# Retention attention in chunks of 512 tokens: pairs inside halves of 256 and a state update for each half

### Which function is being tuned?

```python
# layer 0: causal softmax attention (d_k 128), layer norm, two-of-eight low-rank experts, layer norm
x = _layernorm(x + _L0_attn_ref(x, ...))
x = _layernorm(x + _L0_ffn_ref(x, ...))
# layer 1: the attention that is changed, T = 4096, 1024 columns
Q = X @ W_Q
K = X @ W_K
V = X @ W_V
A = jnp.einsum('btc,bsc->bts', Q, K)
A = A * D                     # D[t,s] = 0.99 ** (t - s) for t >= s, otherwise 0
out = A @ V
out = jnp.swapaxes(out, -2, -1).reshape(B, T, C)
x = _layernorm(x + out)
# last: gate, up and down projections of 3072, with SiLU
x = _layernorm(x + _L1_ffn_ref(x, ...))
```

### What does the change do?

The pair products are kept only inside each half of 256 tokens: columns 512, 384, 256, 128 become 256, 128, 256, 128, in A and in values times pairs. What the first half gives to the second goes through the state. So the state is brought forward twice in a chunk: "T" adds the first two tiles of x2 times values, and ScalarE copies it, unscaled, into a second bf16 buffer Sh; "U" adds the last two tiles, and Sp is copied from that, scaled by the decay of 512 tokens. In "O" the first half of Qm is multiplied by Sp, the second by Sh. The values come first in a chunk (places 0 to 3), T and Q alternate in places 4 to 19, U shares places 20 to 27 with A and O. T is now computed in chunks 0 to 7, U in 0 to 6. Sh lies where a buffer of transposed input was, so the inputs of chunks 5 to 7 share one buffer; the weight loads are ordered anew to match. The tables of places are other numbers.

```diff
@@ -33,12 +33,12 @@
 
 
 R0 = 96
-B_EARLY = (0, 7, 32, 50)
-D_EARLY = (5, 10, 44, 57)
-B_LATE = (-5, 29, 62, 104)
-D_LATE = (28, 62, 102, 152)
-P_EARLY = (1, 2, 7, 10, 24, 32, 42, 45, 47)
-P_LATE = (-14, -12, -5, 15, 21, 24, 52, 53, 59, 92, 93, 98)
+B_EARLY = (-2, 9, 31, 44)
+D_EARLY = (8, 12, 39, 57)
+B_LATE = (-1, 33, 64, 102)
+D_LATE = (28, 61, 95, 150)
+P_EARLY = (0, 2, 8, 13, 24, 30, 37, 39, 43)
+P_LATE = (-14, -12, -7, 15, 21, 24, 49, 52, 61, 94, 95, 98)
 BEGIN = B_EARLY + tuple(R0 + i for i in B_LATE)
 DONE = D_EARLY + tuple(R0 + i for i in D_LATE)
 PLACED = P_EARLY + tuple(R0 + i for i in P_LATE)
@@ -85,23 +85,23 @@
 
 
 
-WO = (-42, -41, -38, -37, -36, -35, -33, -32)
+WO = (-42, -41, -38, -37, -37, -33, -32, -32)
 LN1 = -31
 MID = -21
-BS = (-20, -19, -18, -17, -12, -12, -11, -10)
-LN2 = (-14, -8)
-LN3 = (-27, -21, -15, -12)
+BS = (-20, -19, -18, -17, -12, -12, -11, -8)
+LN2 = (-14, -7)
+LN3 = (-23, -20, -15, -11)
 LN3_0 = tuple(NP + i for i in LN3)
-LN3_H = ((14, 22), (4, 14), (7, 19))
-WO_0 = (32, 32, 34, 35, 36, 38, 38, 41)
-LN1_0 = (38, 45)
-X1_0 = 52
-GATES = 46
-MID_0 = 54
-BS_0 = (55, 56, 56, 67, 73, 73, 75, 78)
-LN2_0 = (70, 82)
-X2_0 = (89, 93)
-M_AT = (50, 51, 53, 54, 55, 56, 57, 59, 60, 68, 72, 73, 74, 75, 78, 81)
+LN3_H = ((14, 24), (5, 17), (6, 20))
+WO_0 = (30, 30, 31, 32, 33, 35, 37, 37)
+LN1_0 = (32, 39)
+X1_0 = 46
+GATES = 41
+MID_0 = 52
+BS_0 = (57, 59, 59, 66, 69, 70, 73, 74)
+LN2_0 = (67, 81)
+X2_0 = (88, 92)
+M_AT = (44, 45, 49, 51, 53, 54, 57, 58, 60, 67, 68, 69, 71, 75, 77, 81)
 
 
 def base(w):
@@ -180,11 +180,12 @@
     n, g = divmod(p - R0, NG)
     if not 0 <= n < NW:
         return keys
-    if g >= 16:
-        return keys + [("VAO"[(g - 16) // 4], n, g % 4)]
-    if g % 2 == 0:
-        return keys + [("Q", n, g // 2)]
-    return keys + ([("T", n - 1, g // 2)] if n else [])
+    if g < 4:
+        return keys + [("V", n, g)]
+    if g >= 20:
+        return keys + [("AO"[(g - 20) // 4], n, g % 4)] + ([("U", n, g - 20)] if n < NW - 1 else [])
+    m = (g - 4) // 2
+    return keys + [("T" if g % 2 else "Q", n, m)]
 
 
 def r_order(end=NP):
@@ -282,7 +283,8 @@
         mid = at(o_mid, KB)
         o_x2 = take(16 * KB)
         x2 = [[at(o_x2 + 8 * KB * i + 2 * KB * j, 2 * KB) for j in range(4)] for i in range(2)]
-        xTw += [at(o_x2 + 8 * KB * i, 8 * KB).rearrange("p (c f) -> p c f", c=8) for i in range(2)] + xTw + xTw
+        xTw += [at(o_x2 + 8 * KB * i, 8 * KB).rearrange("p (c f) -> p c f", c=8) for i in range(2)] + xTw + 3 * [xTw[1]]
+        xTw = xTw[:8]
         o_x2T = take(16 * KB)
         x2T = [at(o_x2T + 8 * KB * i, 8 * KB).rearrange("p (c f) -> p c f", c=8) for i in range(2)]
         a_s = at(o_x2T + 8 * KB, 2 * KB)
@@ -297,6 +299,7 @@
         Vp = [at(o_qm + (8 + i) * KB, KB) for i in range(4)]
         AT = [at(o_qm + (12 + i) * KB, KB) for i in range(4)]
         Sp = at(o_qm + 16 * KB, 8 * KB).rearrange("p (c f) -> p c f", c=8)
+        Sh = at(o_x, 8 * KB).rearrange("p (c f) -> p c f", c=8)
         o_T = take(16 * KB)
         Tst = at(o_T, 16 * KB, F32).rearrange("p (c f) -> p c f", c=8)
         wqT_s = at(o_qm, 16 * KB).rearrange("p (c f) -> p c f", c=8)
...
@@ -572,12 +576,8 @@
                                       start=(ch == 0), stop=(ch == 7))
                 elif kind == "Q":
                     m = key[2]
-                    if m == 0:
-                        if n == 0:
-                            r_ring.wait_emptied(t, *[("X2", i) for i in range(8)])
-                            r_ring.wait_emptied(t, *[("M", i) for i in range(16)])
-                        else:
-                            t.wait_ge(x2T_ld, 64 * n)
+                    if n == 0 and m == 0:
+                        r_ring.wait_emptied(t, *[("M", i) for i in range(16)])
                     for ch in range(NCH):
                         mm = t.matmul(bank[:], M_s[:, ch, 128 * m:128 * (m + 1)],
                                       x2T[n % 2][:, ch, :], start=(ch == 0), stop=(ch == 7))
@@ -585,6 +585,9 @@
                     i = key[2]
                     if n == 0 and i == 0:
                         t.wait_ge(ld_wv1, 16)
+                        r_ring.wait_emptied(t, *[("X2", f) for f in range(8)])
+                    if n and i == 0:
+                        t.wait_ge(x2T_ld, 64 * n)
                     for ch in range(NCH):
                         mm = t.matmul(bank[:], x2T[n % 2][:, ch, 128 * i:128 * (i + 1)],
                                       wv1_s[:, ch, :], start=(ch == 0), stop=(ch == 7))
@@ -592,27 +595,35 @@
                     i = key[2]
                     if i == 0:
                         r_ring.wait_emptied(t, *[("Q", n, m) for m in range(8)])
+                    q1 = 256 * (i // 2 + 1)
                     for m in range(NCH):
-                        mm = t.matmul(bank[:, 128 * i:512], x2T[n % 2][:, m, 128 * i:128 * (i + 1)],
-                                      QmT[:, m, 128 * i:512], start=(m == 0), stop=(m == 7))
+                        mm = t.matmul(bank[:, 128 * i:q1], x2T[n % 2][:, m, 128 * i:128 * (i + 1)],
+                                      QmT[:, m, 128 * i:q1], start=(m == 0), stop=(m == 7))
                 elif kind == "O":
                     c = key[2]
-                    if n:
-                        if c == 0:
+                    if c == 0:
+                        t.wait_ge(sh_sb, 8 * (n + 1))
+                        if n:
                             t.wait_ge(sp_sb, 8 * n)
-                        for ch in range(NCH):
-                            t.matmul(bank[:], Sp[:, ch, 128 * c:128 * (c + 1)], QmT[:, ch, :],
-                                     start=(ch == 0), stop=False)
-                    if c == 0:
                         r_ring.wait_emptied(t, *[(kd, n, i) for kd in "VA" for i in range(4)])
-                    for i in range(4):
-                        mm = t.matmul(bank[:, 128 * i:512], Vp[i][:, 128 * c:128 * (c + 1)],
-                                      AT[i][:, 128 * i:512], start=(n == 0 and i == 0), stop=(i == 3))
+                    for half in range(2):
+                        q0 = 256 * half
+                        state = (Sp, Sh)[half]
+                        if n or half:
+                            for ch in range(NCH):
+                                t.matmul(bank[:, q0:q0 + 256], state[:, ch, 128 * c:128 * (c + 1)],
+                                         QmT[:, ch, q0:q0 + 256], start=(ch == 0), stop=False)
+                        for i in (2 * half, 2 * half + 1):
+                            mm = t.matmul(bank[:, 128 * i:q0 + 256], Vp[i][:, 128 * c:128 * (c + 1)],
+                                          AT[i][:, 128 * i:q0 + 256], start=(n == 0 and i == 0),
+                                          stop=(i % 2 == 1))
                 else:
                     m = key[2]
-                    for i in range(4):
+                    if m == 0:
+                        r_ring.wait_emptied(t, *[("V", n, i) for i in ((0, 1) if kind == "T" else (2, 3))])
+                    for i in ((0, 1) if kind == "T" else (2, 3)):
                         mm = t.matmul(bank[:], x2[n % 2][i][:, 128 * m:128 * (m + 1)], Vp[i],
-                                      start=(i == 0), stop=(i == 3))
+                                      start=(i % 2 == 0), stop=(i % 2 == 1))
                 r_ring.fills(mm, key)
 
             proj_0()
@@ -718,7 +729,7 @@
                 i = j % 2
                 s.wait_ge(ln2_nb, 2 * w + j // 2 + 1)
                 if w >= 2 and j == 0:
-                    r_ring.wait_filled(s, ("T", w - 2, 7))
+                    r_ring.wait_filled(s, ("U", w - 2, 7))
                     s.wait_ge(x2_st, 64 * (w - 1))
                     if w >= 3:
                         s.wait_ge(x2T_ld, 64 * (w - 2))
@@ -766,10 +777,15 @@
                 for key in r_groups(p):
                     group(key)
                 n, g = divmod(p - R0, NG)
-                if 1 <= n < NW and 4 <= g < 20 and g % 2 == 0:
+                if 1 <= n < NW and g < 8:
+                    if g == 0:
+                        r_ring.wait_filled(s, ("O", n - 1, 3))
+                    r_ring.wait_emptied(s, ("U", n - 1, g))
+                    s.activation(Sp[:, g, :], Tst[:, g, :], AF.Copy, scale=G512).then_inc(sp_sb, 1)
+                if 0 <= n < NW and 4 <= g < 20 and g % 2:
                     m = (g - 4) // 2
-                    r_ring.wait_emptied(s, ("T", n - 1, m))
-                    s.activation(Sp[:, m, :], Tst[:, m, :], AF.Copy, scale=G512).then_inc(sp_sb, 1)
+                    r_ring.wait_emptied(s, ("T", n, m))
+                    s.activation(Sh[:, m, :], Tst[:, m, :], AF.Copy).then_inc(sh_sb, 1)
                 if p == GATES + 2:
                     s.wait_ge(gt_dve, 9)
                     s.activation(lrow[:, 40:41], lrow[:, 40:41], AF.Exp).then_inc(gt_exp, 1)
@@ -854,8 +870,9 @@
                 elif kind == "A":
                     i = key[2]
```

(34 more changed lines are left out.)

### What did one profiled run look like?

One profiled execution on the slowest core, in us unless ns is written; L12 is line 12 of the kernel. 1 busy time (PEld: TensorE's weight loads), 2 busy tenths in 40 slices (PEclk: granted clock), 3 DMA queues, 4 the chain that ended last, 5 costly groups with the idle time before them and its releaser, 6 DMA issues.

```text
span 1074.2 us, 15861 instructions; the slowest of 8 cores (1061.2 to 1074.2 us)
## 1 busy us (share of the span) xinstructions
PE 1018.4 (95%) x5190; PEld 482.5 (45%) x5190; DVE 483.9 (45%) x890; ACT 413.3 (38%) x671; POOL 49.0 (5%) x70
## 2 busy tenths in 40 slices
PE   3789979899999999999999999999999999999997
PEld 1444435345444444444544444444444444444443
DVE  0142758495775869574552234233222324322222
ACT  1454455565655555545351132142312323221111
POOL 3002000000000000001302010000000000000000
PEclk8878999999999999999999999999999999999999
DMA  9939684915242943438999965231112111210001
GB/s 189 184 99 148 109 157 65 191 40 139 78 96 86 187 123 89 128 94 134 217 181 191 167 107 127 79 95 52 50 59 79 34 46 40 79 40 1 1 31 68
DMA packets 121634, 109.58 MB, mean 102 GB/s; under 512 B 79699, under 2 KB 96084, under 8 KB 121556
## 3 DMA queue, kind: packets, MB, share of 16 engines
q1 hardware_dynamic: 99684, 69.23, 25.2%
q0 software_dynamic: 21872, 39.34, 22.5%
HBM read 97.56 MB, written 25.17 MB: 114 GB/s over the span
## 4 chain that ended last, share of the span: by engine, by line
PE 84%; DVE 5%; issue 4%; DMA 3%; ACT 2%; SPq 1%; DVEq 0%; ACTq 0%
PE pb L666 31%; PE pb L678 15%; PE pb L582 9%; PE pb L614 4%; PE pb L604 4%; PE pb L589 3%; PE pb L570 3%; PE pb L458 2%; PE pb L470 2%; PE pb L418 2%; DVE st L842 2%; DMA arena<-xT 2%; PE pb L596 2%; PE pb L609 1%; PE pb L540 1%
## 5 line engine op out<-in xcount | busy, mean ns | idle before, releaser
L666 PE MATMUL pb<-arena 128*128 128x512 bf16 x1536 | 332.2, 379 | 0.0
L666 PEld LDWEIGHTS pb<-arena 128*128 128x128 bf16 x1536 | 150.2, 98 | 181.1
L678 PE MATMUL pb<-arena 128*128 128x512 bf16 x768 | 166.4, 379 | 0.0
L1091 DVE SCALAR_TENSOR_TENSOR arena<-pb,arena 128x512 bf16<-128x512 f32 x96 | 65.9, 691 | 222.8 <-PE pb L666 187.2
L815 ACT ACTIVATE arena<-pb 128x512 bf16<-128x512 f32 x96 | 56.5, 597 | 216.4 <-PE pb L666 216.3
L582 PE MATMUL pb<-arena 128*128 128x512 bf16 x512 | 122.1, 382 | 7.9 <-DMA arena<-arena 4.3
L678 PEld LDWEIGHTS pb<-arena 128*128 128x128 bf16 x768 | 75.1, 98 | 90.6
L842 DVE BATCH_NORM_STATS2 st<-arena 128x6 f32<-128x512 f32 x160 | 102.9, 685 | 9.4 <-DVE arena L958 1.9
L758 ACT ACTIVATE arena<-pb 128x512 bf16<-128x512 f32 (+2 forms) x144 | 79.1, 558 | 29.8 <-PE pb L458 22.0
L582 PEld LDWEIGHTS pb<-arena 128*128 128x128 bf16 x512 | 49.8, 98 | 67.4 <-issue 9.7
L1052 DVE TENSOR_TENSOR arena<-arena 128x512 f32<-128x512 f32 (+3 forms) x100 | 65.3, 653 | 22.9 <-ACT arena L758 21.2
(11 more groups left out here) (127 smaller groups left out, 874.9 us busy)
## 6 DMA issues: line engine op xcount, KB each, us to landing
arena<-x SPq DMA_DIRECT2D x7, 2048.0 KB, 9.2
arena<-wgu POOLq DMA_DIRECT2D x23, 512.0 KB, 16.2
x2d<-arena SPq DMA_DIRECT2D x32, 256.0 KB, 2.5
y<-arena SPq DMA_DIRECT2D x15, 512.0 KB, 2.9
arena<-xT POOLq DMA_DIRECT2D x7, 1024.0 KB, 30.6
arena<-wdT POOLq DMA_DIRECT2D x3, 2048.0 KB, 33.9
od<-arena SPq DMA_DIRECT2D x32, 128.0 KB
arena<-od SPq DMA_DIRECT2D x16, 256.0 KB, 5.0
```

Source lines behind the costliest of these rows:

```text
L666: mm = t.matmul(bank[:], wsb[:, ch, :], x3T[q % 2][:, ch, :], start=(ch == 0), stop=(ch == 7))
L678: mm = t.matmul(bank[:], hs[h][:, 128 * j:128 * (j + 1)], wd_blk[h // 8][:, h % 8, 512 * half:512 * (half + 1)], start=(h == 0), stop=(h = ...
L1091: v.scalar_tensor_tensor(hs[h], pb[2 * (h % 4) + 1][:], INV127, hs[h], OP.mult, OP.mult).then_inc(hs_sb, 1)
```

### How long did it take before?

| | us |
|---|---|
| median of 3 runs | 1073.4 (1073.07 to 1074.17) |
| profiled execution, its own time | 1075.78 |
| its span, slowest core (3) | 1074.2 |
| spans of the 8 cores | 1061.2 to 1074.2 |
| TensorE busy | 1018.4 (95%) |
| VectorE busy | 483.9 (45%) |
| ScalarE busy | 413.3 (38%) |

### What happened to the run time?

Change in run time: +3.5%.

The changed kernel takes 1111.0 us (median of 4 runs, 1108.5 to 1112.9), the kernel before 1073.4 us beside it: a ratio of 1.0348, 95% interval 1.0317 to 1.0378. It is 37 us slower, where 9 us faster was forecast. Some executions fall into a slower state of the chip (one of the kernel before took 1243.6 us), so every time and ratio here is of the other, fast executions alone.

The account below looks back on a forecast made before the run. The prediction took TensorE to set the pace from 142 to 577 us. From 1073.4 us it took 12.2 us of matmuls and 3 us of waits at two starts, and added 6 us of new waits: 1064 us, range 1057 to 1071.

Parts of the forecast that it names:

- TensorE's own work: Matmuls of the second attention: 20.4 us removed from pair products and values times pairs, 8.2 us added, net -12.2 us.
- busy 54.4 of 55 us, so TensorE's work counts: From 142 to 577 us TensorE sets the pace, judged from 350 to 405 us, with VectorE busy 40.9 us.
- new waits of 0.8 us per chunk: Where second updates share three banks with short pair groups, TensorE waits anew for VectorE: +6 us in all.
- The term for the two starts: Values first and updates inside chunk 0 shorten two starts that waited 3.2 and 4.3 us: -3 us, an estimate.
- The way to slower that was named: Each chunk's late places become VectorE's, with normalization; TensorE waits 2.5 us per chunk, 20 us in all: 1078 us; slower 0.08.

### Why was the prediction wrong?

**TensorE's own work was right.** The prediction took TensorE's saved and added matmuls, from the durations of their forms, as 12.2 us less. Counted at their undisturbed pace, the stage's matmuls took 408.8 us before and 395.9 us after: 12.9 us less. (The stage is the stretch from the first matmul of the second attention to the first of the gate projection.)

**The main cause: VectorE's queue in its order, with too little of TensorE's work between its turns.** Beyond its matmuls at their undisturbed pace, the stage lost 19.2 us of TensorE's time before and 78.3 us after; waits for VectorE rose from 7.7 to 49.1 us of that. Pair groups, both updates and the outputs pass through three PSUM banks that VectorE empties. VectorE also empties the two banks through which the halves of the first layer's output projection and experts go, and computes the norms' statistics at 0.69 us each. About half of the waits are for each of the two rings. Of the 59.1 us more that the stage lost, 41.4 are put down to VectorE, 7.7 to ScalarE and 6.2 to the clock; whether ScalarE's 64 new copies cost anything by themselves was not tested.

Three runs show that it is VectorE's time. Shortening only the statistics, which the change does not touch, gave 24 us back (1087.1 us). Shortening only both updates' additions gave 20 us (1091.1 us), though VectorE was then busy less than in the kernel before, 272 against 284 us in the stage. Shortening both kinds gave 35 of the 37 us (1075.8 us).

Where the time goes is read from the traces. A chunk has 28 places; the values stood in places 16 to 19, ahead of the pair products in 20 to 23. In chunks 0 to 5 VectorE was busy 94.4 of the 101.3 us of places 16 to 23 before, and 117.0 of 125.3 us after: 93% both times. The change took the four values, 1.7 us each and emptied by ScalarE, and part of the pair products out of these places, and put two-matmul updates into them, each of which VectorE must add at 0.68 us. TensorE's idle time that VectorE ended was 19.8 us in places 16 to 19 and 16.3 us in places 20 to 23, of 42.4 us in all. The values went to places where VectorE has little to do (in places 0 to 7 it is busy 40.7 of 122.3 us, over the eight chunks), and places 16 to 19, which they had left, did not get shorter (72.7 us before, 77.5 us after). The share of this move was not isolated by a run: the state update needs the values of its own chunk first.

**The step that failed: "busy 54.4 of 55 us, so TensorE's work counts".** It does not count one for one. Halving the pairs alone in the kernel before took 20.5 us off TensorE's work, 5.7 us off the stage and 2 us off the time (1074.2 beside 1076.4 us). Adding 13.7 us of pair products back to the changed kernel cost 2 to 3 us (1114.3 against 1111.0 us). The pair groups' long matmuls were time in which VectorE caught up. A TensorE at 99% with VectorE at 74% in the same 55 us was a schedule in balance, not a TensorE limit, and the 74% was an average over places where VectorE was at 93% and places where it was at 42% (0 to 7).

**The term that was mis-sized: new waits of 0.8 us per chunk.** Lost time rose by 59.1 us over eight chunks, 7.4 us per chunk. The prediction set VectorE's 4.1 us of emptying pairs and updates in the last places of a chunk against TensorE's 4.4 us "besides its other work", and left that other work out of the sum. Two statistics instructions alone (1.3 us) are longer than a pair group and an update together (0.61 + 0.43 us at the shorter form), and in one case of the trace 2.4 us of it stood between the update's addition and the masking that TensorE waited for. And only 21.8 of the 54.8 us of idle time that the trace shows in the chunks lie in places 20 to 27, where pairs, outputs and second updates meet; 33.0 us lie in places 0 to 19 (11.6 us before), which the prediction did not look at for new waits.

**The term for the two starts** (3 us taken back from the two waits at the start of the stage) was of the right size: the waits of 3.2 and 4.3 us became 1.4 and 3.8 us, 2.3 us less, for 3 us forecast. The stage also began 9.5 us earlier, which was not in the sum; the new tables of places alone in the old kernel brought 7.4 us of it, and yet made that kernel 7.5 us slower in all (1082.4 us, ratio 1.0070), as the stage then lost 14.0 us more.

**The way to slower that was named** (the late places become VectorE's, its normalization lands there too) had the kind of wait right. It placed it in the late places only, where less than half of the idle time turned out to lie, priced it at 20 us in all and gave it a chance of 0.08.

**Clock.** The granted clock of the stage was 0.978 after and 0.996 before, with six stretches at 0.50, the lower of the two levels (1.2 and 2.4 GHz); ahead of one of them TensorE had been busy 7.3 of 11.4 us. Time lost inside groups, with no wait, rose from 2.8 to 9.0 us. With both updates' additions short it was 1.3 us at a granted clock of 0.999. So in these single profiles about 6 us of the 37 went with the lower clock; that this followed from the waits is likely, as it went when they shrank, but was not tested by itself.

**What the split of the update costs** remains partly open. With one update of four matmuls per group instead of two, the kernel took 1114.4 us, no less than with two: three pair groups then ran through in 2.57 us and TensorE waited for the fourth bank instead. VectorE loses 38 us of work and nothing comes back. That would fit a schedule whose waits only change places, but it was not taken apart further.

The Trainium skill says under "PSUM — Partial Sum Buffer", in "Engine vs sequencer instructions", that VectorE's queue is strict FIFO; the trace agrees: a pair group that TensorE had finished by 493.3 us was masked, in 0.24 us, only at 497.18 us, behind an experts' half, two statistics and two aggregates among others, and TensorE waited with it.

The Trainium skill says under "Perfetto Trace Analysis", in "Matmuls", that independent groups should rotate through PSUM banks so that the emptying of one overlaps the next group's matmuls, and that larger matmuls are more efficient when possible. Rotating through three banks did not hide the emptying here once a group's matmuls (0.43 to 1.0 us) were shorter than VectorE's turn. For TensorE's own pace this case shows no such gain of larger matmuls between 128 and 512 columns (56 and 216 ns from one to the next); what the longer groups gave was time for VectorE.

In "Identifying the Most-Contended Engine" the page "Perfetto Trace Analysis" of the Trainium skill says that matmul busy time is not a good measure of how close TensorE is to its roofline, as matmuls are pipelined. Here busy time fell by 6.0 us where the work fell by 12.9 us, since each gap hides a matmul's tail of some 0.16 us (379 ns of one against 216 ns to the next).

### What carries over to other kernels?

Before TensorE's work is taken out of a tuned stage, lay the emptying engine's whole queue beside it for the places concerned, with everything else that it does there, and not only the instructions that the change adds. Take its busy share over those places and not over a long window: here it was 93% in places 16 to 23 where a window of 55 us showed 74%. Where both engines are close to full, long matmul groups are the other engine's catching-up time. This suggests leaving groups that ScalarE empties in the places where VectorE has its long work, or moving that work with them; neither was tried here. A cheap test ahead of the rewrite is to leave the work out alone: halving the pairs alone was worth 2 us of 20.5, and would have told that the saving could not pay for anything new.

### What did the runs show of the hardware?

Matmuls of 256 and 128 columns with a new weight tile each keep the pace of their columns: eight of 256 took 1.03 us and eight of 128 took 0.61 us from first start to last end, which leaves 108 and 56 ns from one to the next when the last one's 0.27 and 0.22 us are taken off. So shorter matmuls as such cost TensorE little here. VectorE's state addition from PSUM took 0.68 us at 512 columns, its masking 0.42 us at 256 and 0.27 us at 128 columns: half of the columns saves less than half of the time, which may be one more reason why VectorE did not keep up with pair groups that became half as long for TensorE.
